# Second coupling call of a two-layer macaron kernel: three products in place of four for the first layer

## The chip, the cores and the metric

The kernel runs on the eight NeuronCores of one Trainium2 chip, one sequence of 2048 tokens by 1024 channels per core, with no traffic between cores. The metric is the device time of the slowest core, in microseconds (us). Engines are named as in the profile: PE (TensorE; PEld is its weight load), DVE (VectorE), ACT (ScalarE), POOL (GpSimd), SP (the queue that starts DMAs).

## The reference, cut to what matters

Layer 0 applies a coupling block, an attention, and the coupling block again; layer 1 has two ternary-weight feed-forward blocks and an attention. The change touches only the second coupling block:

```python
def _coupling_net(h, w1, b1, w2, b2, w3, b3, w4, b4):
    h = _gelu(h @ w1 + b1)
    h = _gelu(h @ w2 + b2)
    h = _gelu(h @ w3 + b3)
    return jax.nn.sigmoid(h @ w4 + b4)
def _twist(x):
    o_r, o_i, p_r, p_i = jnp.split(x, 4, axis=-1)
    return jnp.concatenate([p_r, -p_i, -o_r, o_i], axis=-1)
out = x
for _ in range(NUM_CYCLES):      # 3
    tf = _coupling_net(out, cn_w1, ...)
    combined = 0.7 * gf + 0.3 * tf          # gf: a small net on the mean over the sequence
    coupling = BASE_COUPLING + adaptive_range * (combined - 0.5) * 2.0
    out = out + coupling * _twist(out)
...
x = x + 0.5 * _L0_ffn_ref(_layernorm(x, axis=-1), ...)
```

Since `out` stays a u + b twist(u) with u the normalised input and a, b scalars per token, the first layer of all three cycles needs only two products per tile: W1 u and W1 twist(u).

## The kernel before

A core holds its sequence transposed, as four tiles t of 512 tokens; a tile of `u` is eight 128x512 chunks (channels 0 to 127 and so on), and a product of the first layer is eight matmuls, one per chunk, into one PSUM bank. `pe_ffn0` / `act_ffn0` / `dve_ffn0` write one coupling call on three engines; call "a" opens the program and call "b", the second, follows attention 0 (`*_attn0`). Every engine runs its list strictly in the order written; semaphores tie the lists together.

Call b, tile 0: `pe_l1` makes 16 groups (g 0 to 7: W1 u, g 8 to 15: W1 twist(u), whose negated parts `nub` DVE writes in `dve_nu`), eight matmuls each, over a ring of banks 0 to 2. DVE copies each group from PSUM to `Y0b` or `Y1b` (`dve_ev`, L734). Between the groups stand the layer norm of tile 3 (`ln_mean` L331, `ln_e2` L340) and, on ACT, its squares and the sums over tokens `act_gsum` (L563). Then `pe_gc` (L517) runs the small net.

The main loop has 12 steps y = 3t + k, t the tile and k the cycle. A step on PE: layer 2 (L606, 32 matmuls, each chunk c waits for ACT's `h1` of that chunk), one fill, layer 3 (L617, 8 matmuls), one fill, layer 4 (L625, 2 matmuls), then three fills (four at k = 2). A fill of call b is one group of eight matmuls of tile t + 1's first layer (`pe_fill`, L486), or at t = 3 a group of the next feed-forward layer (`pe_fc`, L1261, weights `wfcA`, which SP loads after the last first-layer product). On ACT a step is `h1` (L676, eight), `h2` (L682, four), `h3` (L689, two), the tanh `tT` (L699). On DVE it is two evictions, then, once `tT` is there, the coefficients (L808, L817 or L829) and for k = 0 and 1 the `mix` chunks (L814/L815, L825 to L827) that the next step's `h1` reads, then three evictions. At k = 2 DVE instead updates x: L845, L847, L850 to L854 and the last add L859, with four evictions strewn between them; the next step's `h1` reads the next tile's Y and waits for no mix. The evictions of the next tile but one stand behind this update in DVE's list.

POOL and SP only start DMAs there: POOL loads `cn1b` (W1, call b) at L866, `cn2` at L868 and the small net's weights at L426 to L429, the latter behind a wait for the last attention product.

## Time and profile before

| | us |
|---|---|
| median of 3 runs | 2583.71 |
| runs | 2582.24 to 2594.3 |
| the profiled execution | 2581.05 |
| its span, slowest of 8 cores (core 1) | 2580.0 |
| spans of the 8 cores | 2554.4 to 2580.0 |
| PE busy / DVE busy / ACT busy | 2346.3 / 1526.2 / 1290.4 |

The span runs from the first to the last instruction of core 1; the 1.05 us beside it are start and end. PE is busy 91% of it, and matmul rows show about 0.38 us each where back to back they start 0.216 us apart, so positions in the timeline say more than the busy sums. Call b's first layer runs from 695.8 to 924.5 us of the span.

### The profile page before, as it was taken

The numbers are of one execution on the slowest core, as the hardware profiler recorded it, in microseconds if no ns is written. First come the engines' busy times: TensorE is split into PE (matmuls) and PEld (weight loads), VectorE is DVE, ScalarE is ACT, GpSimd is POOL, SyncE is SP. The second block draws the span as 40 slices with busy tenths as digits, with TensorE's granted clock in tenths as the row PEclk, the third lists the DMA queues.
The fourth block names the chain that finished last, engine by engine and source line by source line (L and its number), as shares of the span: only waits on it lengthen the run. The fifth ranks groups of instructions, "written<-read, shape, count | busy, mean of one in ns | idle before, by whom it ended". The sixth has DMA issues, their size and how long they took to land.

```text
span 2580.0 us, 34493 instructions; the slowest of 8 cores (2554.4 to 2580.0 us)
## 1 busy us (share of the span) xinstructions
PE 2346.3 (91%) x11510; PEld 976.2 (38%) x11510; DVE 1526.2 (59%) x2380; ACT 1290.4 (50%) x1947; POOL 40.5 (2%) x65
## 2 busy tenths in 40 slices
PE   5788899899789999999999987897989989999999
PEld 1333344444334434444444322232222234444444
DVE  4478666786536779385756555454342247657583
ACT  4666554432455565162534233557778855344351
POOL 1000000000000000000000000000000000000000
PEclk9899999999899999999999989799999999999999
DMA  9366923566300022001120510101020030000000
GB/s 226 74 187 190 176 84 101 178 207 161 42 1 1 1 66 70 1 34 36 31 66 1 122 46 1 70 34 38 1 99 1 1 131 1 33 1 34 1 33 34
DMA packets 82938, 168.42 MB, mean 65 GB/s; under 512 B 5200, under 2 KB 30032, under 8 KB 82768
## 3 DMA queue, kind: packets, MB, share of 16 engines
q1 hardware_dynamic: 59472, 123.02, 14.7%
q0 software_dynamic: 23296, 43.19, 8.9%
q8 instruction: 100, 1.64, 0.3%
q14 instruction: 70, 0.57, 0.1%
HBM read 165.34 MB, written 27.26 MB: 75 GB/s over the span
## 4 chain that ended last, share of the span: by engine, by line
PE 75%; DVE 8%; ACT 7%; issue 5%; DMA 5%; DVEq 0%; ACTq 0%; SPq 0%; POOLq 0%
PE ps L1287 17%; PE ps L1261 16%; PE ps L486 6%; PE ps L606 5%; PE ps L1518 4%; PE ps L1673 3%; PE ps L1689 3%; PE ps L1553 2%; PE ps L1515 2%; PE ps L972 2%; PE ps L1695 2%; ACT p L1746 2%; PE ps L331 1%; PE ps L617 1%; PE ps L1016 1%
## 5 line engine op out<-in xcount | busy, mean ns | idle before, releaser
L1287 PE MATMUL ps<-h,wpr 128*128 128x512 bf16 x2048 | 449.8, 381 | 0.0
L1746 ACT ACTIVATE p<-ps,neg 128x1024 bf16<-128x1024 f32 (+1 forms) x320 | 300.0, 984 | 85.0 <-PE ps L1673 84.3
L1287 PEld LDWEIGHTS ps<-h,wpr 128*128 128x128 fp8e4 x2048 | 200.9, 98 | 246.3 <-issue 8.5
L1261 PE MATMUL ps<-u,wfcB 128*128 128x512 bf16 x1024 | 224.2, 381 | 5.2 <-ACT h L1310 5.2
L1261 PE MATMUL ps<-u,wfcA 128*128 128x512 bf16 x1024 | 224.9, 380 | 3.0 <-DMA wfcA<-wfcq 3.0
L1310 ACT ACTIVATE h<-ps 128x512 bf16<-128x512 f32 x256 | 152.5, 596 | 115.0 <-PE ps L1261 103.2
L1395 DVE SCALAR_TENSOR_TENSOR ft<-fmean,negc,ps 128x512 f32<-128x512 f32 x64 | 47.8, 747 | 251.1 <-PE ps L1287 226.9
L1354 DVE TENSOR_TENSOR acc<-acc,h 128x512 f32<-128x512 f32 x248 | 171.4, 691 | 29.4 <-ACT h L1310 9.8
L606 PE MATMUL ps<-h,cn 128*128 128x512 bf16 x768 | 178.7, 388 | 10.3 <-ACT h L676 9.5
L1359 DVE TENSOR_TENSOR acc<-acc,hsq 128x512 f32<-128x512 f32 x248 | 171.4, 691 | 0.3 <-issue 0.3
L1313 ACT ACTIVATE hsq<-h 128x512 bf16<-128x512 bf16 x256 | 161.7, 631 | 13.8 <-DVE acc L1359 6.0
L1673 PE MATMUL ps<-u,kT 64*128 64x512 bf16 (+3 forms) x640 | 116.1, 357 | 37.3 <-ACT p L1746 34.5
L1261 PEld LDWEIGHTS ps<-u,wfcB 128*128 128x128 fp8e4 x1024 | 100.5, 98 | 127.7 <-issue 8.4
L1261 PEld LDWEIGHTS ps<-u,wfcA 128*128 128x128 fp8e4 x1024 | 100.4, 98 | 124.6 <-issue 4.5
L1689 PE MATMUL ps<-p,v 128*64 128x512 bf16 (+3 forms) x640 | 121.5, 376 | 5.9 <-DVE p L1782 3.2
L486 PE MATMUL ps<-u,cn1a 128*128 128x512 bf16 x384 | 100.1, 396 | 18.1 <-DVE Y0a L734 7.2
L606 PEld LDWEIGHTS ps<-h,cn 128*128 128x128 bf16 x768 | 74.2, 99 | 111.8 <-issue 35.4
L1695 PE MATMUL ps<-p,mats 128*64 128x512 bf16 (+3 forms) x640 | 114.3, 353 | 1.0 <-DVE osum L1762 1.0
L676 ACT ACTIVATE h<-mix,vec 128x512 bf16<-128x512 bf16 x128 | 85.1, 715 | 43.1 <-DVE mix L827 31.4
L1574 ACT ACTIVATE raw<-ps,vec 128x512 bf16<-128x512 f32 x64 | 44.1, 689 | 122.8 <-PE ps L1518 120.7
L682 ACT ACTIVATE h<-ps,vec 128x512 bf16<-128x512 f32 x96 | 58.3, 690 | 80.5 <-PE ps L606 80.5
L1673 PEld LDWEIGHTS ps<-u,kT 64*128 64x128 bf16 x640 | 33.6, 93 | 165.8 <-issue 165.6
(266 smaller groups left out, 3283.0 us busy)
## 6 DMA issues: line engine op xcount, KB each, us to landing
qaA<-wprT SPq DMA_DIRECT2D x32, 512.0 KB, 8.4
qaD<-wfcT POOLq DMA_DIRECT2D x32, 512.0 KB, 8.3
qs<-wfcT SPq DMA_DIRECT2D x32, 512.0 KB, 4.9
qs<-wprT SPq DMA_DIRECT2D x32, 512.0 KB, 4.8
x<-xs_a SPq DMA_DIRECT2D x7, 2048.0 KB, 10.1
x<-xT SPq DMA_DIRECT2D x4, 2048.0 KB, 16.4
wpr<-wprq SPq DMA_DIRECT2D x2, 4096.0 KB, 16.4
xs_a<-x SPq DMA_DIRECT2D x4, 2048.0 KB, 7.8
```

What stands on the lines that cost most here:

```text
L486: i = T.matmul(b, w[:, c, g % 8 * 128:g % 8 * 128 + 128], src, start=(c == 0), stop=(c == 7))
L606: i = T.matmul(self.bank(3 + m), sb["cn2"][:, c, m * 128:m * 128 + 128], sb["h1"][:, c, :], start=(c == 0), stop=(c == 7))
L1261: i = T.matmul(self.bank(self.fbank(call, t, m)), self.wfc(m)[:, c, :], sb["u"][:, t % 2, c, :], start=(c == 0), stop=(c == 7))
L1287: i = T.matmul(self.bank(self.fbank(call, t, 32 + m)), sb["wpr"][:, c, m * 128:m * 128 + 128], self.hx(c), start=(c == 0), stop=(c == 31))
L1310: S.activation(self.hx(m), self.bank(self.fbank(call, t, m)), AF.Gelu).then_inc(*s["h"].up(call, t, m))
L1313: own(S.activation(sb["hsq"][:, m % 2], self.hx(m), AF.Square), s["h"]).then_inc(*s["hq"].up(call, t, m))
L1354: own(V.tensor_tensor(sb["acc1"], sb["acc1"], hm, ALU.add), s["a1"]).then_inc(*s["a1"].up(call, t, m))
L1359: own(V.tensor_tensor(sb["acc2"], sb["acc2"], sb["hsq"][:, m % 2], ALU.add), s["a2"]).then_inc(*s["a2"].up(call, t, m))
L1673: m = T.matmul(self.bank(i % 2 * 2 + h, c0), sb["kT"][hp, p, kb * 128:kb * 128 + 128], self.qo(t)[hp, p, c0:], start=True, stop=True)
L1689: T.matmul(self.bank(4, c0)[hp, :], sb["v"][:, kb, p * 128 + 64 * h:p * 128 + 64 * h + 64], sb["p1"][:, i % 4, h, c0:], start=first, stop= ...
L1695: m = T.matmul(self.bank(5, c0)[hp, :], sb["ones1"][:, 0:64], sb["p1"][:, i % 4, h, c0:], start=first, stop=last)
L1746: S.activation(sb["p1"][:, i % 4, :, c0:], src[:, :, c0:], AF.Exp, bias=sb["neg1"][:, t, p:p + 1], scale=0.125).then_inc(*s["p1"].up(i))
```

## The change

Split W1 and u by halves of their channels: with J = diag(1, -1) on a half's two quarters, `nub` becomes u_lo + J u_hi (two DVE tensor_tensor, `dve_nu`), and POOL rewrites the weights once (`pool_weights`, eight tensor_tensor of 128x2x512): `cn1s` = W_lo + W_hi J-wise, and the upper half of `cn1b` less (W_lo J). A unit m of a tile (`pe_l1b`, m = 0 to 7) is then three products of four matmuls, K1 from `nub`, P2 from u_hi, P3 from u_lo, in three banks; ACT copies K1 to SBUF in f32 (`act_k1`), and DVE makes chunk m = K1 + P2 and chunk m + 8 = K1 - P3 (`dve_evb`). At tile 0 two units alternate between banks 0 to 2 and 3 to 5; later tiles have banks 0 to 2 alone. The eight units are spread as `unit(g)` says: at k = 0 and 1 one after layer 2, one after layer 3, one after layer 4; at k = 2 one after layer 2, one after layer 3, none after layer 4. `nub` of tile 0 is made in attention 0, of tile t + 2 in step k = 2 ahead of the x update; the wait ahead of `wfcA` is now for the last eviction. The wait signals `xa1` to `xa4`, `xa8` of layer 1 are one signal `xa` with counts (not shown in the diff).

```diff
@@ -259,4 +259,6 @@
         at("nua", [128, 4, 512], BF16, so + 48 * K)
         at("nub", [128, 4, 512], BF16, so)
+        at("cn1s", [128, 4, 1024], BF16, so + 4 * K)
+        at("k1", [128, 2, 512], F32, so + 12 * K)
         at("cn2", [128, 8, 512], BF16, so + 64 * K)
         at("h1", [128, 8, 512], BF16, so + 72 * K)
@@ -415,4 +417,16 @@
             G.memset(sb["scal"][:, i:i + 1], v).then_inc(*s["eps"].up(i))
 
+    def pool_weights(self):
+
+        s, G, sb = self.s, self.G, self.sb
+        w, w3, f = sb["cn1b"], sb["cn1s"], s["gw"]
+        G.wait_ge(*s["cn1"].ge("b"))
+        for h in range(2):
+            c = slice(512 * h, 512 * h + 512)
+            G.tensor_tensor(w3[:, 0:2, c], w[:, 0:2, c], w[:, 4:6, c], ALU.add).then_inc(*f.up(h, 0))
+            G.tensor_tensor(w3[:, 2:4, c], w[:, 2:4, c], w[:, 6:8, c], ALU.subtract).then_inc(*f.up(h, 1))
+            own(G.tensor_tensor(w[:, 4:6, c], w[:, 4:6, c], w[:, 0:2, c], ALU.subtract), f).then_inc(*f.up(h, 2))
+            G.tensor_tensor(w[:, 6:8, c], w[:, 6:8, c], w[:, 2:4, c], ALU.add).then_inc(*f.up(h))
+
     def pool_ffn0(self, call):
         s, G, sb = self.s, self.G, self.sb
@@ -421,4 +435,6 @@
             G.dma_start(sb["cn2"], self.wsrc("cn_w2")).then_inc(*s["cn2"].dma(call))
         else:
+            G.wait_ge(*s["qout"].ge(63))
+            self.pool_weights()
             G.wait_ge(*s["pv"].ge(3, 7))
             G.wait_ge(*s["qst0"].ge(62))
@@ -456,5 +472,5 @@
             Q.dma_start(sb["x"][:, 3], self.tile("xT", 3)).then_inc(*s["xre"].dma())
         else:
-            Q.wait_ge(*s["l1"].ge("b", 63))
+            Q.wait_ge(*s["y"].ge("b", 63))
             Q.dma_start(sb["wfcA"], self.wsrc("wfcq")[:, :, 0:2048]).then_inc(*s["fw"].dma("a"))
             Q.wait_ge(*s["xup"].ge("b", 2))
@@ -487,4 +503,34 @@
         i.then_inc(*s["l1"].up(call, n))
 
+    def pe_l1b(self, t, m):
+
+        s, T, sb = self.s, self.T, self.sb
+        u, w, nu, w3 = sb["u"][:, t], sb["cn1b"], sb["nub"], sb["cn1s"]
+        n, o = 16 * t + m, 3 * (m % 2) if t == 0 else 0
+        col = slice(m * 128, m * 128 + 128)
+        if t == 0 and m == 0:
+            T.wait_ge(*s["gw"].ge(m // 4))
+            T.wait_ge(*s["exp"].ge(39))
+        if t == 0 and m == 1:
+            T.wait_ge(*s["pvt"].ge(3, 7))
+        if t == 0 and m == 4:
+            T.wait_ge(*s["gw"].ge(1))
+        if m == 0:
+            T.wait_ge(*s["lnu"].ge(("b", t)))
+            T.wait_ge(*s["nu"].ge("b", t))
+        if t == 0 and m >= 2:
+            T.wait_ge(*s["y"].ge("b", n + 6))
+        elif t:
+            T.wait_ge(*s["y"].ge("b", n + 7 if m else n - 1))
+        for c in range(4):
+            i = T.matmul(self.bank(o), w[:, c, col], nu[:, c, :], start=(c == 0), stop=(c == 3))
+        i.then_inc(*s["l1k"].up(t, m))
+        for c in range(4):
+            i = T.matmul(self.bank(o + 1), w[:, 4 + c, col], u[:, 4 + c, :], start=(c == 0), stop=(c == 3))
+        i.then_inc(*s["l1"].up("b", n))
+        for c in range(4):
+            i = T.matmul(self.bank(o + 2), w3[:, c, col], u[:, c, :], start=(c == 0), stop=(c == 3))
+        i.then_inc(*s["l1"].up("b", n + 8))
+
     def pe_wvo(self, g):
         s, T, sb = self.s, self.T, self.sb
@@ -499,5 +545,14 @@
         i.then_inc(*s["l1"].up("a", n))
 
+    def unit(self, g):
+
+        k, j = min(g // 5, 2), g - 5 * min(g // 5, 2)
+        return 3 * k + j if j < 3 and 3 * k + j < 8 else None
+
     def pe_fill(self, call, t, g):
+        if call == "b" and t < 3:
+            if self.unit(g) is not None:
+                self.pe_l1b(t + 1, self.unit(g))
+            return
         if t < 3:
             self.pe_l1(call, t + 1, g)
@@ -553,10 +608,17 @@
         V.wait_ge(f.sem, f.n)
 
-    def act_gsum(self, call, t, junk):
+    def act_k1(self, t, m):
+        s, S, sb = self.s, self.S, self.sb
+        S.wait_ge(*s["l1k"].ge(t, m))
+        if t or m >= 2:
+            S.wait_ge(*s["y"].ge("b", 16 * t + m + 6 if m >= 2 else 16 * t - 2 + m))
+        S.activation(sb["k1"][:, m % 2, :], self.bank(3 * (m % 2) if t == 0 else 0), AF.Identity).then_inc(*s["k1"].up(t, m))
+
+    def act_gsum(self, call, t, junk, chunks=range(8)):
         s, S, sb = self.s, self.S, self.sb
         nj = junk.shape[1]
         S.wait_ge(*s["lnu"].ge((call, t)))
         g = s["gacc"]
-        for c in range(8):
+        for c in chunks:
             if c % nj == 0 and g.n:
                 S.wait_ge(g.sem, g.n)
@@ -580,8 +642,15 @@
             i.then_inc(*s["lnmean"].up(("a", 0)))
             self.ln_e2(("a", 0), 7)
-        for g in range(16):
+        for m in range(8 if call == "b" else 0):
+            self.pe_l1b(0, m)
+            if m == 0:
+                T.wait_ge(*s["lnvar"].ge(("b", 2)))
+                self.ln_mean(("b", 3), sb["u"][:, 3], 7)
+            if m == 1:
+                self.ln_e2(("b", 3), 7)
+        for g in range(16 if call == "a" else 0):
             self.pe_l1(call, 0, g)
-            t = g // 4 + 1 if call == "a" else 3
-            if (call == "a" and g < 12) or (call == "b" and g < 4):
+            t = g // 4 + 1
+            if g < 12:
                 if g % 4 == 1:
                     T.wait_ge(*s["lnvar"].ge((call, t - 1)))
@@ -592,5 +661,5 @@
         T.wait_ge(*s["cn2"].ge(call))
         if call == "b":
-            T.wait_ge(*s["pvt"].ge(3, 7))
+            T.wait_ge(*s["y"].ge("b", 15))
             T.wait_ge(*s["rl"].ge(3))
         for t in range(4):
@@ -656,7 +725,17 @@
         else:
             S.wait_ge(*s["radd"].ge(3, 7))
-            self.ln_act1(("b", 3), sb["x"][:, 3], 7, ("b", 2))
+            self.ln_act0(("b", 3), sb["x"][:, 3], ("b", 2))
+            self.act_k1(0, 0)
+            self.ln_act1c(("b", 3), 7, ("b", 2))
+            self.act_k1(0, 1)
+            self.ln_act1b(("b", 3), sb["x"][:, 3])
+            self.act_k1(0, 2)
             self.ln_act2(("b", 3))
-        self.act_gsum(call, 3, sb["junk"])
+            for m in range(3, 7):
+                self.act_k1(0, m)
+                self.act_gsum(call, 3, sb["junk"], (2 * m - 6, 2 * m - 5))
+            self.act_k1(0, 7)
+        if call == "a":
+            self.act_gsum(call, 3, sb["junk"])
         self.act_gc(call)
         for t in range(4):
@@ -681,4 +760,7 @@
                     S.wait_ge(*s["l2"].ge(call, y, m))
                     S.activation(sb["h2"][:, m, :], self.bank(3 + m), AF.Gelu, bias=sb["cn_b2"][:, m:m + 1]).then_inc(*s["h2"].up(call, y, m))
+                b3 = call == "b" and t < 3
+                if b3:
+                    self.act_k1(t + 1, 3 * k)
                 if f1:
                     self.act_fc("a", 0, 5 * k)
@@ -688,4 +770,6 @@
                     S.wait_ge(*s["l3"].ge(call, y, m))
                     S.activation(sb["h3"][:, m, :], self.bank(3 + m), AF.Gelu, bias=sb["cn_b3"][:, m:m + 1]).then_inc(*s["h3"].up(call, y, m))
+                if b3:
+                    self.act_k1(t + 1, 3 * k + 1)
                 if f1:
                     self.act_fc("a", 0, 5 * k + 1)
@@ -698,4 +782,6 @@
                     S.wait_ge(*s["gs"].ge())
                 S.activation(sb["tT"], self.bank(5), AF.Tanh, bias=sb["scal"][:, 1:2], scale=0.5).then_inc(*s["tz"].up(call, y))
+                if b3 and k < 2:
+                    self.act_k1(t + 1, 3 * k + 2)
                 if call == "b" and y == 6:
                     S.wait_ge(*s["xup"].ge("b", 0))
@@ -718,4 +804,8 @@
         V.wait_ge(*s["lnu"].ge((call, t)))
         u, nu = sb["u"][:, t], sb["nu" + call]
+        if call == "b":
+            V.tensor_tensor(nu[:, 0:2, :], u[:, 0:2, :], u[:, 4:6, :], ALU.add).then_inc(*s["nu"].up(call, t, 0))
+            V.tensor_tensor(nu[:, 2:4, :], u[:, 2:4, :], u[:, 6:8, :], ALU.subtract).then_inc(*s["nu"].up(call, t))
+            return
         V.tensor_scalar(nu[:, 0:2, :], u[:, 6:8, :], -1.0, None, ALU.mult).then_inc(*s["nu"].up(call, t, 0))
         V.tensor_scalar(nu[:, 2:4, :], u[:, 0:2, :], -1.0, None, ALU.mult).then_inc(*s["nu"].up(call, t))
@@ -728,4 +818,7 @@
                 V.wait_ge(*s["xup"].ge("b", 2))
             return self.dve_fc("a", 0, g)
+        if call == "b":
+            m = self.unit(g)
+            return self.dve_evb(t, m) if m is not None else None
         if g == 0 and t >= 2:
             V.wait_ge(*s["xup"].ge(call, t - 2))
@@ -734,4 +827,17 @@
         V.tensor_copy(dst, self.bank(n % 3)).then_inc(*s["y"].up(call, n))
 
+    def dve_evb(self, t, m):
+        s, V, sb = self.s, self.V, self.sb
+        n, o = 16 * t + m, 3 * (m % 2) if t == 0 else 0
+        Y = sb[f"Y{t % 2}b"]
+        if m == 0 and t >= 2:
+            V.wait_ge(*s["xup"].ge("b", t - 2))
+        k1 = sb["k1"][:, m % 2, :]
+        V.wait_ge(*s["k1"].ge(t, m))
+        V.wait_ge(*s["l1"].ge("b", n))
+        V.tensor_tensor(Y[:, m, :], k1, self.bank(o + 1), ALU.add).then_inc(*s["y"].up("b", n))
+        V.wait_ge(*s["l1"].ge("b", n + 8))
+        V.tensor_tensor(Y[:, m + 8, :], k1, self.bank(o + 2), ALU.subtract).then_inc(*s["y"].up("b", n + 8))
+
     def dve_q(self, n):
         s, V, sb = self.s, self.V, self.sb
@@ -767,13 +873,11 @@
                     self.ln_dve2(("a", t), u[:, t])
         else:
-            V.wait_ge(*s["qout"].ge(63))
-            self.dve_nu("b", 0)
             V.wait_ge(*s["radd"].ge(3, 7))
             self.ln_cast(("b", 3), x[:, 3], u[:, 3])
-            for g in range(16):
-                self.dve_ev("b", 0, g)
-                if g == 3:
+            for m in range(8):
+                self.dve_evb(0, m)
+                if m == 1:
                     self.ln_dve1(("b", 3), u[:, 3], 7)
-                if g == 5:
+                if m == 2:
                     self.ln_dve2(("b", 3), u[:, 3])
         self.dve_gx(call)
@@ -785,5 +889,5 @@
             for k in range(3):
                 y = 3 * t + k
-                if k == 0 and t < 3:
+                if k == 0 and t < (3 if call == "a" else 1):
                     self.dve_nu(call, t + 1)
                 elif k == 0 and call == "a":
@@ -798,4 +902,6 @@
                 self.dve_ev(call, t + 1, 5 * k)
                 self.dve_ev(call, t + 1, 5 * k + 1)
+                if call == "b" and k == 2 and t < 2:
+                    self.dve_nu(call, t + 2)
                 if call == "b" and y == 7:
                     V.wait_ge(*s["xup"].ge("b", 0))
@@ -1185,4 +1291,7 @@
                     if m in (2, 5, 7):
                         self.ln_dve2(("b", k), u[:, k])
+                    if m == 2:
+                        V.wait_ge(*s["qout"].ge(63))
+                        self.dve_nu("b", 0)
 
 
@@ -1242,5 +1351,5 @@
         if call == "a" and t == 0:
             if m < 3:
-                T.wait_ge(*s["y"].ge("b", 61 + m))
+                T.wait_ge(*s["y"].ge("b", 63))
             elif m < 16:
                 T.wait_ge(*s["h"].ge("a", 0, m - 3))
@@ -1817,9 +1926,9 @@
         Q.wait_ge(*s["xsb"].ge())
         Q.wait_ge(*s["xst3"].ge("a"))
-        Q.dma_start(x0, self.tile("xs_a", 3)).then_inc(*s["xa4"].dma())
+        Q.dma_start(x0, self.tile("xs_a", 3)).then_inc(*s["xa"].dma(4))
         Q.wait_ge(*s["rot"].ge(2, 15))
         Q.dma_start(sb["cs"], self.d["rope"].ap()[:, 3]).then_inc(*s["cs"].dma(3))
         Q.wait_ge(*s["lnE2"].ge(("q", 3)))
-        Q.dma_start(x0, self.tile("xs_b", 0)).then_inc(*s["xa8"].dma())
+        Q.dma_start(x0, self.tile("xs_b", 0)).then_inc(*s["xa"].dma(8))
         Q.wait_ge(*s["kg"].ge(3, 23))
         for t, n in ((1, "xa5"), (2, "xa6"), (3, "xa7")):
```

PE's list from layer 4 of step y = 2 (k = 2 of tile 0) on. Before, up to the first fill of y = 3:

```order
L625 MATMUL ps<-h_92,w4r 128x512 x2
L486 MATMUL ps<-u,cn1b 128x512 x2
L486 MATMUL ps<-nub,cn1b 128x512 x4
L486 MATMUL ps<-u,cn1b 128x512 x4
L486 MATMUL ps<-nub,cn1b 128x512 x4
L486 MATMUL ps<-u,cn1b 128x512 x4
L486 MATMUL ps<-nub,cn1b 128x512 x4
L486 MATMUL ps<-u,cn1b 128x512 x4
L486 MATMUL ps<-nub,cn1b 128x512 x4
L486 MATMUL ps<-u,cn1b 128x512 x2
L606 MATMUL ps<-h_85,cn_84 128x512 x32
L486 MATMUL ps<-u,cn1b 128x512 x8
```

and now, up to layer 4 of y = 3 (L675 layer 2, L686 layer 3, L694 layer 4):

```order
L694 MATMUL ps<-h_94,w4r 128x512 x2
L675 MATMUL ps<-h_87,cn_86 128x512 x32
L526 MATMUL ps<-nub,cn1b 128x512 x4
L529 MATMUL ps<-u,cn1b 128x512 x4
L532 MATMUL ps<-u,cn1s 128x512 x4
L686 MATMUL ps<-h_89,cn_93 128x512 x8
L526 MATMUL ps<-nub,cn1b 128x512 x4
L529 MATMUL ps<-u,cn1b 128x512 x4
L532 MATMUL ps<-u,cn1s 128x512 x4
L694 MATMUL ps<-h_94,w4r 128x512 x2
```

The four groups (32 matmuls) that stood between layer 4 and the next layer 2 at k = 2 are gone; each fill between the layers grew from eight matmuls to twelve. At k = 0 and 1 one unit stands behind layer 4 in place of three groups.

DVE's list at the x update at the end of y = 2. Before:

```order
L734 CAST Y1b<-ps 128x512
L847 TENSOR_TENSOR Y0b<-u,b_99 128x4096
L734 CAST Y1b<-ps 128x512
L850 TENSOR_TENSOR Y0b<-Y0b 128x1024
L851 TENSOR_TENSOR Y0b<-Y0b 128x1024
L734 CAST Y1b<-ps 128x512
L853 TENSOR_TENSOR Y0b<-Y0b 128x1024
L854 TENSOR_TENSOR Y0b<-Y0b 128x1024
L859 TENSOR_TENSOR x<-x,Y0b 128x4096
L720 TENSOR_SCALAR nub<-u 128x1024
L721 TENSOR_SCALAR nub<-u 128x1024
L734 CAST Y0b<-ps 128x512 x2
```

now, ahead of and in the update (`nub` of tile 2, the coefficients, the products):

```order
L807 TENSOR_TENSOR nub<-u 128x1024
L808 TENSOR_TENSOR nub<-u 128x1024
L935 TENSOR_SCALAR c_97<-tT,gs 128x512
L936 TENSOR_TENSOR ct<-c_97,b_101 128x512
L937 TENSOR_TENSOR c_98<-c_97,a_100 128x512
L938 SCALAR_TENSOR_TENSOR a_100<-a_100,ct 128x512
L939 SCALAR_TENSOR_TENSOR b_101<-b_101,c_98 128x512
L951 TENSOR_TENSOR Y0b<-u,a_100 128x4096
L953 TENSOR_TENSOR Y0b<-u,b_101 128x4096
L956 TENSOR_TENSOR Y0b<-Y0b 128x1024
L957 TENSOR_TENSOR Y0b<-Y0b 128x1024
L959 TENSOR_TENSOR Y0b<-Y0b 128x1024
```

and its end, with the first evictions of tile 2 (`k_85` is the copy of K1):

```order
L960 TENSOR_TENSOR Y0b<-Y0b 128x1024
L965 TENSOR_TENSOR x<-x,Y0b 128x4096
L838 TENSOR_TENSOR Y0b<-k_85,ps 128x512
L840 TENSOR_TENSOR Y0b<-k_85,ps 128x512
L838 TENSOR_TENSOR Y0b<-k_85,ps 128x512
L840 TENSOR_TENSOR Y0b<-k_85,ps 128x512
L914 TENSOR_SCALAR c_97<-tT,gs 128x512
```

The evictions strewn through the update have gone ahead of it, and so have the two rows of `nub`; the first evictions of the next tile but one still stand behind the add to x, now two instructions for a unit.

## Rows read from the trace of the kernel before

**Rows 1.** Stretches of core 1: busy us (instructions) of PE, PEld, DVE, ACT, POOL, then clock, DMA, GB/s.
```profile
695.80:748.18 52.38, 35.93 (x189) 15.54 (x187) 26.12 (x34) 26.75 (x68) 3.09 (x4) 0.86 0.23 32
805.71:861.76 56.05, 55.46 (x256) 24.56 (x254) 39.43 (x56) 28.75 (x45) 0.00 (x0) 1.00 0.00 1
```
**Rows 2.** Chain that ended last: start us, us, what; tile 0, small net, wait for wfcA.
```profile
720.00 20.88 PE ps L486 x96
...
742.62 0.95 PE ps L517 x32
...
924.95 9.54 DMA wfcA<-wfcq
```
**Rows 3.** Timeline, step y = 3 (k = 0): start us, us, instruction [idle before].
```profile
812.46 1.89 PE L486 MATMUL ps<-u,cn1b 128*128 128x512 bf16 x8
...
818.38 0.69 ACT L699 ACTIVATE tT<-ps,scal 128x512 bf16<-128x512 f32 x1 [1.16 <-PE ps L625]
...
821.28 2.67 ACT L676 ACTIVATE h<-mix,vec 128x512 bf16<-128x512 bf16 x4 [2.21 <-DVE mix L815]
...
823.25 7.07 PE L606 MATMUL ps<-h,cn 128*128 128x512 bf16 x32
```
**Rows 4.** Timeline, step y = 4 (k = 1), from ACT's h2 on.
```profile
829.77 2.43 ACT L682 ACTIVATE h<-ps,vec 128x512 bf16<-128x512 f32 x4 [2.87 <-PE ps L606]
...
830.15 1.89 PE L486 MATMUL ps<-u,cn1b 128*128 128x512 bf16 x8
...
836.08 0.69 ACT L699 ACTIVATE tT<-ps,scal 128x512 bf16<-128x512 f32 x1 [1.16 <-PE ps L625]
...
840.70 1.34 ACT L676 ACTIVATE h<-mix,vec 128x512 bf16<-128x512 bf16 x2 [3.93 <-DVE mix L827]
...
841.57 7.67 PE L606 MATMUL ps<-h,cn 128*128 128x512 bf16 x32 [0.46 <-ACT h L676]
```
**Rows 5.** Timeline, step y = 5 (k = 2), up to layer 2 of y = 6.
```profile
849.08 0.59 PE L486 MATMUL ps<-u,cn1b 128*128 128x512 bf16 x2
...
855.01 0.69 ACT L699 ACTIVATE tT<-ps,scal 128x512 bf16<-128x512 f32 x1 [1.16 <-PE ps L625]
...
861.60 4.70 PE L606 MATMUL ps<-h,cn 128*128 128x512 bf16 x21
```
**Rows 6.** Timeline of DVE: start and last add of x's update at y = 2; evictions.
```profile
799.76 0.41 DVE L829 TENSOR_SCALAR c<-tT,gs 128x512 bf16<-128x512 bf16 x1 [0.58 <-ACT tT L699]
...
811.73 4.42 DVE L859 TENSOR_TENSOR x<-x,Y0b 128x4096 f32<-128x4096 f32 x1
...
825.38 1.88 DVE L734 CAST Y0b<-ps 128x512 bf16<-128x512 f32 x3
```
**Rows 7.** Timeline of PE after a short and a longer idle time.
```profile
922.99 0.59 PE L486 MATMUL ps<-u,cn1b 128*128 128x512 bf16 x2 [1.50 <-DVE Y1b L734]
...
934.73 3.15 PE L1261 MATMUL ps<-u,wfcA 128*128 128x512 bf16 x8 [2.95 <-DMA wfcA<-wfcq]
...
937.67 2.36 PE L617 MATMUL ps<-h,cn 128*128 128x512 bf16 x8
```
**Rows 8.** Timeline, from step y = 7 to y = 9.
```profile
903.32 7.37 PE L606 MATMUL ps<-h,cn 128*128 128x512 bf16 x32
...
910.53 0.59 PE L486 MATMUL ps<-u,cn1b 128*128 128x512 bf16 x2
...
916.46 0.69 ACT L699 ACTIVATE tT<-ps,scal 128x512 bf16<-128x512 f32 x1 [1.16 <-PE ps L625]
...
921.16 5.02 ACT L676 ACTIVATE h<-Y1b,vec 128x512 bf16<-128x512 bf16 x8
...
941.60 0.59 PE L625 MATMUL ps<-h,w4r 128*128 128x512 bf16 x2
```
**Rows 9.** Timeline of ACT: a copy of one bank.
```profile
715.32 0.58 ACT L365 ACTIVATE var<-ps 128x512 f32<-128x512 f32 x1
```
**Rows 10.** Timeline of POOL: its one idle stretch there.
```profile
696.68 0.87 POOL L426 DMA_DIRECT2D gc<-gc_w  x1 [50.22 <-PE ps L1016]
```

14 lines of the change are left out of this document (7 added, 7 removed), and 2 rows, old and new, of the table SIGS.

## Prediction

> **What bounds the kernel now.** I read the busy shares first: PE is busy 91% of the span, DVE 59%, ACT 50%, and the stretches of the second coupling call say more than that: one tile's three steps (805.71 to 861.76) take 56.05 us with PE busy for 55.46 of them and the clock granted in full, 2.4 GHz; the opening (695.8 to 748.18) has PE busy 35.93 of 52.38 us at a mean of 0.86 [rows 1]. So the main loop is bound by PE, and the opening partly by others. The chain of waits says the same: 96 matmuls in a row, 20.88 us, end tile 0's first layer, and a DMA of 9.54 us is waited for where the feed-forward layer begins [rows 2]. But a step is also a chain through all engines (layer 2, h2, layer 3, h3, layer 4, tanh, DVE's coefficients and mix, h1, layer 2), and the fills stand in it as much as beside it: those ahead of layer 4 delay the tanh, those behind it cover the tanh's way back. The timeline rows of three steps show this [rows 3 to 5].
>
> **What is removed.** Per tile 128 matmuls become 96. From the chain one costs 20.88/96 = 0.2175 us, so the four tiles hold 128 x 0.2175 = 27.8 us less of PE work. That would be the gain if PE never waited. It will wait, so I walk the steps. S is the start of the first fill behind layer 2; a unit of 12 matmuls takes 2.6 us, a fill of 8 took 1.73.
>
> **A step's head, all steps.** Before, S to tanh is 818.38 - 812.46 = 5.92 us [rows 3]. Two fills grow by 0.87 us each: tanh at S + 7.65. A copy of K1 is priced by ACT's copy of one bank, 0.58 us [rows 9], an eviction with the f32 operand by DVE's evictions, 1.88/3 = 0.63 us [rows 6]. Unit 2 needs unit 1's last eviction (one set of three banks): h2 ends at S + 2.1 [rows 4], the copy and two evictions at S + 3.9, and layer 3 at S + 4.3, so that wait costs nothing; after layer 4 the same wait costs 0.4 us, behind which nothing hangs at k = 1 and 2.
>
> **k = 0** (y = 0): tanh to h1 is 2.90 us [rows 3], h1 to layer 2 is 841.57 - 840.70 = 0.87 [rows 4]; layer 2 at S + 7.65 + 3.77 = 11.42, where it was 823.25 - 812.46 = 10.79. A layer 2 that starts out of idle time takes longer, 903.32 to 910.53 against 823.25 to 830.15, 0.3 us [rows 3, 4, 8], of which I take half: **+0.8**. The longer fills ahead of layer 4 cost more than the shorter ones behind it give.
>
> **k = 1** (y = 1, 4): tanh to layer 2 took 5.49 us and was already bare [rows 4]; the whole 1.73 us lands on the path. PE is idle for 2.7 us there (unit over at S + 10.4, layer 2 at 13.1). What such a gap does to the clock: after 1.50 us idle eight matmuls ran on at 0.216 us apart; after 2.95 us the next eight took 3.15 and the following eight 2.36, 1.7 us more than 2 x 1.89, the mark of 1.2 GHz [rows 7]. Layer 2 here is paced by DVE's mix (7.67 against 7.07 us), which hides part: I take 1.0, between 0 and 1.7. **+2.7 each.**
>
> **k = 2** (y = 2, 5): nothing stands behind layer 4. The tanh (0.69 in its row, some 0.6 to the next instruction) and 0.87 for the first h1 bring layer 2 to S + 9.11 where it was 861.60 - 849.08 = 12.52 [rows 5]. With the 0.15 of an idle start **-3.3 each**, idle 1.6 us. h1 reads Y, not mix, so this step can gain.
>
> **The new wait** (y = 3, 6). DVE's update of x: from the coefficient to the end of the last add 799.76 to 811.73 + 4.35 = 16.3 us, four evictions within (2.4): 13.9 [rows 6]. Now unit 7's evictions end at S + 7.65 and the two rows of `nub` (priced as 128x1024 DVE work, 0.6 each) push the coefficient to S + 8.9: the update ends at S + 22.8. The next S is S + 9.11 + 7.07 (layer 2 [rows 3]) = 16.2, so unit 0 of the next tile is evicted at new S + 6.7 to 8.0, and unit 1, in PE's list ahead of layer 4, starts at 8.0 in place of 4.3: 3.6 us idle, and the 1.7 us of a slow restart [rows 7]. Before, a ring of three banks let three fills pass the update. Layer 2 at 16.8 for 10.79: **+6.2** for y = 3; y = 6 has two squares of the next norm between K1's copy and h1, 0.7 more: **+6.9**.
>
> **y = 7 to 9.** y = 7 waits for a norm (S at 886.2 to layer 2 at 903.32 [rows 8]), whose cast and mean stand behind the same tanh: -0.1, 0. y = 8: tanh to h1 4.70 us (the norm's Ln and Exp), so layer 2 at S + 7.65 + 4.70 + 0.87 = 13.2 for 14.2: -1.0 [rows 8]. `wfcA` is now asked for at S + 7.7, ahead of layer 2, and its 9.54 us [rows 2] end with it; h3 of y = 9 then waits for ACT's first feed-forward chunk, which waits for the update of x (S + 24.6), so layer 4 comes at S + 27.4 where it was 941.60 - 910.53 = 31.07. Both together **-3.7**.
>
> **The opening.** Behind `ln_e2` 96 matmuls become 72: 24 x 0.2175 = -5.2. Two copies of K1 ahead of ACT's last squares (0.58 each, one of them partly in a gap) +0.6, waits for evictions between units 4 and 6 +0.2, and the last eviction is one either way. The small net (742.62 [rows 2]) starts 4.4 to 4.8 earlier: I take **-4.8**. The cast ahead of the mean also loses `nub`, which moves into attention 0, into a gap of DVE there.
>
> **POOL.** Eight additions of 128x1024 lie in its idle stretch of 50.2 us [rows 10]. No row shows POOL adding. By DVE's rows one lies between 0.63 (half the elements) and 4.42 us (four times the elements) [rows 6]; I take 1.3 by elements, and even 4.42 gives 35 us, which ends ahead of the first unit. Cost 0; if each held DVE up for as long, 8 x 1.3 = 10 us. The Trainium skill (GPSIMD Engine Reference, Performance versus the Vector engine) has 2.6 cycles an element at 1.2 GHz for a two-input add: an estimate of 2.2 us each, 18 us in all, and the sum would be the same.
>
> **Sum.** 0.8 + 2 x 2.7 - 2 x 3.3 + 6.2 + 6.9 - 0.1 - 3.7 - 4.8 = **+4.1 us**. On the profiled execution's own 2581.05 that is 2585.1; the median lies 2.66 above it, 2583.71, so I forecast **2587.8**, 0.16% slower, which is within the 0.5% (13 us) that a measurement of this kernel can tell from no change. PE work of 27.8 us goes and comes back as waits.
>
> **Rivals.**
>
> *A, faster: the update of x doesn't stand in the way.* If DVE reaches unit 0 in time (the update starts earlier, or PE runs layer 3 and 4 late enough), y = 3 and 6 cost 0.8 each in place of 13.1: -7.4, 2576; with the clock terms gone too, -9.4. For it: DVE is busy 39.4 of 56 us [rows 1]. Against: the order is fixed and the sum above has DVE without a gap. Only if the waits at k = 1 vanish as well does it pass 13 us; the end of that line is 2583.7 - 27.8 = 2556.
>
> *B, slower: the clock.* The opening, with gaps, had 0.86 as its mean [rows 1]. If the loop's new gaps (one per step, 0.9 to 3.6 us) bring steps y = 0 to 8 to that, their PE work of 3 x 55.46 - 96 x 0.2175 = 145.5 us [rows 1, 2] takes 145.5 x (1/0.86 - 1) = 23.7 us more, less the 5.4 of clock already in the sum: 2583.7 + 4.1 + 18.3 = 2606. It passes 0.5% from a mean clock of about 0.91 down. Against: a gap of 1.5 us left no mark [rows 7], and only four of the new gaps are longer than 2 us.
>
> *C, slower: POOL's additions hold DVE.* In the idle stretch of POOL, DVE's norms and `radd` stand on the path. At 10 us the time is 2583.7 + 14 = 2598; at nothing, the forecast. It decides from 9 us. Beside it stands a rule of the Trainium skill (SBUF — State Buffer, Who interferes with whom): a DVE instruction with two SBUF inputs and a GpSimd one that reads SBUF exclude each other for a whole instruction. No row here shows both at work.
>
> *D: nothing moves,* the removed products were covered and the new waits are too: 2584.
>
> **Chances.** Forecast with D 0.62; A 0.17, of which 0.06 is beyond 0.5%; B 0.12, of which 0.08 beyond; C 0.09, of which 0.06 beyond. So faster 0.06, same 0.80, slower 0.14. The range reaches below to A with its clock terms gone (2583.7 - 9.4 = 2574.3, and 1 us for the roundings of the steps: 2573), and above past C (2598) into B, 5 us of it: 2603.
>
> **What would show it.** Right: layer 2 of y = 1 and 4 starts 13 us behind S and those of y = 2 and 5 at 9 us; PE idle 3.6 us ahead of unit 1 at y = 3 and 6, released by DVE's eviction; `wfcA` no longer waited for; 96 matmuls a tile; the small net 4 to 5 us earlier. Wrong: unit 1 of y = 3 starting right behind layer 3 (A); the clock below 0.91 from y = 0 to 8 (B); DVE rows of 128x4096 longer than 2.3 us while POOL adds (C); a step whose tanh is not at S + 7.65.

## The result, and the profile after

The changed kernel takes **2601.27 us** (median of 7 runs, 2598.43 the fastest) where the kernel before took 2584.18 in the same session: ratio **1.0063, 95% interval 1.0043 to 1.0082**, so 16 us slower. The forecast was 2587.8 (0.16% slower); the result lies in its range of 2573 to 2603, but on the side to which "slower by over 0.5%" had given 0.14.

The profiled execution is the one of 2598.43 us (span 2597.4, core 6). The cores begin the second coupling call at times that differ by 19 us (26 in the kernel before), so I compare stretches, each a mean over the eight cores from their timelines. "Stretch A" runs from POOL's issue of `cn_w2` to the first unit of the first layer, "B" from there to layer 2 of y = 0, "C" from there to the first matmul of the feed-forward layer, "D" from there to the end. In some executions of any of these kernels the cores of one die run longer at a lower granted clock: ratios and intervals leave such executions out, the medians of all runs do not (so a median can lie above what its ratio says), and stretches are read on the cores that were not disturbed.

| us, mean of 8 cores | A | B | C | D | A to D |
|---|---|---|---|---|---|
| before | 52.6 | 53.2 | 186.1 | 1644.9 | 1936.8 |
| the change | 59.8 | 48.4 | 198.7 | 1645.5 | 1952.4 |
| difference | +7.2 | -4.8 | +12.6 | +0.6 | +15.6 |

And from layer 2 to layer 2, step by step (the column is the step y that it spans):

| us, mean | 0 | 1 | 2 | 3 | 4 | 5 | 6 | 7 | 8 | 9 |
|---|---|---|---|---|---|---|---|---|---|---|
| before | 19.4 | 18.3 | 20.0 | 17.7 | 18.3 | 20.0 | 17.7 | 24.0 | 21.4 | 21.4 |
| the change | 20.0 | 20.0 | 17.3 | 25.2 | 20.0 | 16.6 | 25.7 | 24.7 | 20.4 | 20.3 |

**Stretches.** The windows that answer to [rows 1], on core 6: the opening, and the three steps from S of y = 3 to S of y = 6.
```profile
705.52:754.54 49.02, 31.24 (x156) 12.93 (x154) 25.07 (x32) 30.88 (x76) 3.14 (x4) 0.83 0.25 34
818.90:881.00 62.10, 51.77 (x224) 21.70 (x223) 40.36 (x56) 32.91 (x54) 0.00 (x0) 0.95 0.00 1
```
PE has 224 matmuls for 256, and 51.77 us of work for 55.46, yet the tile takes 62.1 us for 56.05: PE now idles for 10.3 of them, and its clock is 0.95, no longer in full.

**The new wait.** PE in step y = 3, to read beside [rows 3]: layer 2, unit 0 (three rows, its first shown), unit 1, layer 4, layer 2 of the next step.
```profile
812.17 7.07 PE L675 MATMUL ps<-h,cn 128*128 128x512 bf16 x32 [1.59 <-ACT h L755]
819.08 1.03 PE L526 MATMUL ps<-nub,cn1b 128*128 128x512 bf16 x4
...
828.11 1.87 PE L526 MATMUL ps<-nub,cn1b 128*128 128x512 bf16 x4 [4.56 <-DVE Y0b L840]
829.77 1.91 PE L529 MATMUL ps<-u,cn1b 128*128 128x512 bf16 x4
831.48 1.79 PE L532 MATMUL ps<-u,cn1s 128*128 128x512 bf16 x4
833.11 0.60 PE L694 MATMUL ps<-h,w4r 128*128 128x512 bf16 x2
...
837.61 4.69 PE L675 MATMUL ps<-h,cn 128*128 128x512 bf16 x21 [0.30 <-ACT h L755]
```
DVE behind it, answering to [rows 6]: the coefficient, the last add of the update of x, and the two evictions of unit 0 for which PE waits.
```profile
812.06 0.41 DVE L935 TENSOR_SCALAR c<-tT,gs 128x512 bf16<-128x512 bf16 x1
...
822.02 4.42 DVE L965 TENSOR_TENSOR x<-x,Y0b 128x4096 f32<-128x4096 f32 x1
826.68 0.69 DVE L838 TENSOR_TENSOR Y0b<-k,ps 128x512 bf16<-128x512 f32 x1 [0.24 <-DVE x L965]
827.29 0.68 DVE L840 TENSOR_TENSOR Y0b<-k,ps 128x512 bf16<-128x512 f32 x1
```
PE stands for 4.56 us, and its next 12 matmuls take 5.0 us (828.11 to 833.11) where 2.6 is their time at 2.4 GHz: the granted clock over them is 0.51, close to 1.2 GHz.

**The other steps.** PE and the tanh in y = 4 and 5, beside [rows 4] and [rows 5]:
```profile
844.52 1.03 PE L526 MATMUL ps<-nub,cn1b 128*128 128x512 bf16 x4
...
857.65 7.68 PE L675 MATMUL ps<-h,cn 128*128 128x512 bf16 x32 [2.37 <-ACT h L755]
865.17 1.03 PE L526 MATMUL ps<-nub,cn1b 128*128 128x512 bf16 x4
...
874.26 7.07 PE L675 MATMUL ps<-h,cn 128*128 128x512 bf16 x32 [1.59 <-ACT h L755]
```
```profile
852.17 0.69 ACT L783 ACTIVATE tT<-ps,scal 128x512 bf16<-128x512 f32 x1 [1.54 <-PE ps L694]
...
872.82 0.69 ACT L783 ACTIVATE tT<-ps,scal 128x512 bf16<-128x512 f32 x1 [1.54 <-PE ps L694]
```
Both tanh stand at S + 7.65 (852.17 - 844.52, 872.82 - 865.17); layer 2 at S + 13.13 and S + 9.09; PE idles 2.37 and 1.59 us ahead of it, where 2.7 and 1.6 were expected.

**POOL and DVE.** POOL's eight additions, where [rows 10] showed it idle:
```profile
648.24 2.13 POOL L426 TENSOR_TENSOR cn1s<-cn1b 128x1024 bf16<-128x1024 bf16 x1
650.32 2.13 POOL L427 TENSOR_TENSOR cn1s<-cn1b 128x1024 bf16<-128x1024 bf16 x1
652.52 4.06 POOL L428 TENSOR_TENSOR cn1b<-cn1b 128x1024 bf16<-128x1024 bf16 x1
656.54 4.16 POOL L429 TENSOR_TENSOR cn1b<-cn1b 128x1024 bf16<-128x1024 bf16 x1
...
669.85 2.57 POOL L429 TENSOR_TENSOR cn1b<-cn1b 128x1024 bf16<-128x1024 bf16 x1
```
DVE in the same stretch: three casts of x, two adds to x, the two products of a norm.
```profile
645.45 13.28 DVE L384 CAST u<-x 128x4096 bf16<-128x4096 f32 x3
658.65 0.68 DVE L1284 TENSOR_TENSOR pt<-ps,rv 128x512 bf16<-128x512 f32 x1
659.37 1.89 DVE L1286 TENSOR_TENSOR x<-x,pt 128x512 f32<-128x512 f32 x1
...
661.89 1.89 DVE L1286 TENSOR_TENSOR x<-x,pt 128x512 f32<-128x512 f32 x1
...
663.71 4.20 DVE L389 TENSOR_TENSOR u<-u,mub 128x4096 bf16<-128x4096 bf16 x1
...
670.37 4.21 DVE L396 TENSOR_TENSOR u<-u,rstd 128x4096 bf16<-128x4096 bf16 x1
```
The same operations in the kernel before, on core 1 (timeline of DVE):
```profile
643.69 7.06 DVE L382 CAST u<-x 128x4096 bf16<-128x4096 f32 x3
651.25 0.69 DVE L1178 TENSOR_TENSOR pt<-ps,rv 128x512 bf16<-128x512 f32 x1 [0.51 <-PE ps L1016]
651.98 0.69 DVE L1180 TENSOR_TENSOR x<-x,pt 128x512 f32<-128x512 f32 x1
657.66 0.69 DVE L1178 TENSOR_TENSOR pt<-ps,rv 128x512 bf16<-128x512 f32 x1 [4.99 <-PE ps L1016]
...
658.99 2.28 DVE L387 TENSOR_TENSOR u<-u,mub 128x4096 bf16<-128x4096 bf16 x1
```
A cast grows from 2.35 to 4.43 us, the norm's product from 2.28 to 4.20, the add to x from 0.69 to 1.89; each by about the length of one addition on POOL (2.13) or less. The row that reads one input from PSUM (`pt`) stays at 0.68. Three of POOL's own additions grow from 2.13 to between 4.05 and 4.16, three to 2.56 or 2.57. The two engines take turns, a whole instruction each. That is the rule that the prediction named, for two inputs, from the Trainium skill (SBUF — State Buffer, Who interferes with whom), and which holds there for a cast in its fast form too: such a DVE instruction and a GpSimd one that reads SBUF exclude each other for a whole instruction. The trace agrees, the casts included. The Trainium skill's figure for an add (GPSIMD Engine Reference, Performance versus the Vector engine) gave an estimate of 2.2 us; the row has 2.13.

What this does to PE, at the sums of the norms of the next two tiles. First the change, core 6, then the kernel before, core 1:
```profile
668.79 3.57 PE L333 MATMUL ps<-u,mats 128*128 128x512 bf16 x8 [6.35 <-DVE var L391]
...
687.16 1.89 PE L333 MATMUL ps<-u,mats 128*128 128x512 bf16 x8 [1.45 <-DVE var L391]
```
```profile
662.13 1.89 PE L331 MATMUL ps<-u,mats 128*128 128x512 bf16 x8 [1.45 <-DVE var L389]
...
678.34 1.89 PE L331 MATMUL ps<-u,mats 128*128 128x512 bf16 x8 [1.45 <-DVE var L389]
```
Up to the first of these rows DVE's instructions are 10.5 us longer (three casts 6.2, two adds to x 2.4, one product 1.9). Before, DVE stood idle for 5.5 us on the same way (0.51 + 4.99), which leaves 5.0; PE's wait for DVE grows by 4.9, from 1.45 to 6.35. The other 2.2 us come behind it (687.16 - 668.79 = 18.37 for 678.34 - 662.13 = 16.21): the eight matmuls after the idle time take 3.57 us for 1.89, at a granted clock of 0.50. So of the 7 us some 5 are PE's wait for DVE, and most of the rest is TensorE's slow clock after it.

**y = 7 to 9**, answering to [rows 8]: the first unit of y = 8, layer 2, the feed-forward block and layer 4 of y = 9.
```profile
931.89 1.03 PE L526 MATMUL ps<-nub,cn1b 128*128 128x512 bf16 x4
...
945.11 9.01 PE L675 MATMUL ps<-h,cn 128*128 128x512 bf16 x32 [5.71 <-ACT h L755]
953.95 1.89 PE L1370 MATMUL ps<-u,wfcA 128*128 128x512 bf16 x8
...
959.13 0.76 PE L694 MATMUL ps<-h,w4r 128*128 128x512 bf16 x2
```
`wfcA` is no longer waited for, and layer 4 of y = 9 starts 27.24 us behind S of y = 8. Layer 2 of y = 9, after 5.71 us of idle, takes 9.01 us for 7.07.

### The profile page after: what moved, and what is told of

Same layout as the page of the kernel before. It is cut to its first block, busy times and chain, and to the rows that moved or that the text cites. A ratio compares the mean times of both kernels' runs of the same rounds, so it can differ in the third digit from the quotient of the medians.

```text
span 2597.4 us, 34345 instructions; the slowest of 8 cores (2575.1 to 2597.4 us)
## 1 busy us (share of the span) xinstructions
PE 2328.1 (90%) x11382; PEld 965.1 (37%) x11382; DVE 1541.1 (59%) x2380; ACT 1303.7 (50%) x1979; POOL 64.6 (2%) x73
## 4 chain that ended last, share of the span: by engine, by line
PE 73%; DVE 10%; ACT 7%; issue 5%; DMA 5%; DVEq 0%; ACTq 0%; SPq 0%; POOLq 0%
PE ps L1396 17%; PE ps L1370 16%; PE ps L675 5%; PE ps L1627 4%; PE ps L1782 3%; PE ps L1798 3%; PE ps L502 2%; PE ps L1662 2%; PE ps L1624 2%; PE ps L1078 2%; PE ps L1804 2%; ACT p L1855 2%; PE ps L1122 1%; PE ps L333 1%; PE ps L686 1%
## 5 line engine op out<-in xcount | busy, mean ns | idle before, releaser
L1396 PEld LDWEIGHTS ps<-h,wpr 128*128 128x128 fp8e4 x2048 | 200.9, 98 | 246.1 <-issue 8.1
L675 PE MATMUL ps<-h,cn 128*128 128x512 bf16 x768 | 179.9, 391 | 24.7 <-ACT h L755 24.0
L1422 ACT ACTIVATE hsq<-h 128x512 bf16<-128x512 bf16 x256 | 161.2, 630 | 13.9 <-DVE acc L1468 6.0
L675 PEld LDWEIGHTS ps<-h,cn 128*128 128x128 bf16 x768 | 74.7, 100 | 127.7 <-issue 49.1
L502 PE MATMUL ps<-u,cn1a 128*128 128x512 bf16 x384 | 100.5, 397 | 19.4 <-DVE Y1a L827 8.2
L342 PE MATMUL ps<-sq,mats 128*128 128x512 bf16 x192 | 59.1, 415 | 41.8 <-ACT sq L375 26.8
L1007 DVE SCALAR_TENSOR_TENSOR qo<-qs,qt,ql 128x1024 fp8e4<-128x1024 f32 x64 | 82.2, 1284 | 22.3 <-DMA wprq<-qo 12.8
```

Of the source, the lines that this page charges most:

```text
L502: i = T.matmul(b, w[:, c, g % 8 * 128:g % 8 * 128 + 128], src, start=(c == 0), stop=(c == 7))
L675: i = T.matmul(self.bank(3 + m), sb["cn2"][:, c, m * 128:m * 128 + 128], sb["h1"][:, c, :], start=(c == 0), stop=(c == 7))
L1396: i = T.matmul(self.bank(self.fbank(call, t, 32 + m)), sb["wpr"][:, c, m * 128:m * 128 + 128], self.hx(c), start=(c == 0), stop=(c == 31))
L1422: own(S.activation(sb["hsq"][:, m % 2], self.hx(m), AF.Square), s["h"]).then_inc(*s["hq"].up(call, t, m))
```

## The experiments

The main theory after the result: the 15.6 us are three things. POOL's additions cost 7 us through DVE (taken as nothing in the sum); the update of x stands in the way for 15 us at y = 3 and 6; the other step terms are as walked. The rivals: that the loss in stretch A comes from something else that moved, that it isn't the update which PE waits for, and that the clock carries the loop's loss.

**e1: the change without the additions.** `cn1s` is loaded by a DMA from `cn_w1`, and `cn1b` isn't changed; the sums of the weights are left out, so the first layer computes with other weights.
```diff
-        for h in range(2):
-            c = slice(512 * h, 512 * h + 512)
-            G.tensor_tensor(w3[:, 0:2, c], w[:, 0:2, c], w[:, 4:6, c], ALU.add).then_inc(*f.up(h, 0))
...
+        G.dma_start(w3, self.wsrc("cn_w1")[:, 0:4]).then_inc(*f.dma(0))
+        f.new[(1,)] = f.n
```


> The changed kernel without POOL's eight additions: cn1s is filled by one DMA of the raw first half of W1 and cn1b stays as loaded, so the first layer's products have wrong weights and the same durations. Theory (POOL's additions hold DVE): from the cn2 load to the first unit 52.5 us as before, in place of 59.8; the whole 7 us under the changed kernel, about +9 on the kernel before. Rival (the stretch is longer because of nub in attention 0, 1.2 us of DVE, or of another order there): the stretch stays at 59 to 60 and the time at +16.

**e2: the kernel before, with the eight additions.** They write to memory that nothing reads; the rest is the kernel before, but for SP's request for `wfcA`, which now waits for the additions too (over long before it).
```diff
+            G.wait_ge(*s["qout"].ge(63))
+            G.wait_ge(*s["cn1"].ge("b"))
...
+                G.tensor_tensor(w3[:, 0:2, c], w[:, 0:2, c], w[:, 4:6, c], ALU.add).then_inc(*f.up("w", h, 0))
+                G.tensor_tensor(w3[:, 2:4, c], w[:, 2:4, c], w[:, 6:8, c], ALU.subtract).then_inc(*f.up("w", h, 1))
...
```


> The kernel before with POOL's eight additions put in at the same place, their sums written to unused memory: the output is the reference's. Theory: +7 us on the kernel before (ratio 1.003), the three casts to u at 4.4 us each in place of 2.4, u minus mub at 4.2 in place of 2.3. Rival (the additions cost only together with the moved nub or the changed wait): below +2 us.

Measured, e1: 2594.04 us (median of all runs), ratio to the kernel before 1.002 (1.0004 to 1.0036); stretch A 52.6, A to D 1943.7, which is 8.7 less than the change (7.2 of them in A, the rest spread over B, C and D). e2: 2587.62, ratio 1.0014 (1.0003 to 1.0025); A 59.7, A to D 1943.0, 6.2 more than the kernel before, each of its other stretches within 0.6. Its casts take 4.43 us and its product 4.20, as the theory had it, and on core 0 PE waits 6.33 us for DVE where the change has 6.35. In the program's time the theory of e2 misses: a ratio of 1.003 was expected, and 1.0014 is 3.6 us, half of what stretch A shows. Taking the additions out gives 7.2 us back in stretch A, putting them into the old kernel costs 7.1 there: the loss of stretch A is the additions, and nothing else that the change moved.

**e4: the last add of the update split.** Computes the same.
```diff
...
-                    V.tensor_tensor(xt, xt, m1, ALU.add).then_inc(*s["xup"].up(call, t))
+                    if call == "b" and t < 2:
+                        V.tensor_tensor(xt[:, 0:2, :], xt[:, 0:2, :], m1[:, 0:2, :], ALU.add).then_inc(*up.up(call, t, 6))
+                        V.wait_ge(up.sem, up.n)
+                        self.dve_evb(t + 2, 0)
+                        V.tensor_tensor(xt[:, 2:8, :], xt[:, 2:8, :], m1[:, 2:8, :], ALU.add).then_inc(*s["xup"].up(call, t))
```


> The changed kernel with the add to x cut in two (chunks 0 and 1, then the rest) and unit 0's two evictions of the next tile but one between them. Theory (at y = 3 and 6 PE waits for those evictions, which stand behind the update): layer 2 to layer 2 at y = 3 and 6 falls from 25.4 and 25.7 us by 4 to 5.5 each, so 8 to 11 us under the changed kernel, +5 to +8 on the one before. Rival (the longer fills and the clock make these steps long): they stay within 1 us, the time too.

**e5: the additions later**, behind tile 1's norm. Computes the same.
```diff
             G.wait_ge(*s["qout"].ge(63))
+            G.wait_ge(*s["lnu"].ge(("b", 1)))
             self.pool_weights()
```


> The changed kernel with POOL's additions held until the norm of tile 1 is done, where DVE has its longest idle time (11 us for PE). Theory (they cost only where they meet DVE's two-input work): 5 to 7 us of the 7.3 come back, the cn2 load to the first unit 53 to 55 us. Rival (they cost wherever they are, or the first unit now waits for them): the stretch at 59 or more.

Measured, e4: 2588.95, ratio 1.0021 (1.001 to 1.0031); y = 3 21.0 us (from 25.2), y = 6 22.0 (from 25.7), stretch C 192.0 (from 198.7), A to D 1946.4. PE's timeline in y = 3 of e4, core 6, follows: unit 1 starts after 1.36 us of idle in place of 4.56, on the same eviction's release, and runs at full clock; the next wait shows behind it, for the second part of the add.
```profile
817.45 1.02 PE L526 MATMUL ps<-nub,cn1b 128*128 128x512 bf16 x4 [1.36 <-DVE Y0b L840]
818.31 1.03 PE L529 MATMUL ps<-u,cn1b 128*128 128x512 bf16 x4
819.18 1.03 PE L532 MATMUL ps<-u,cn1s 128*128 128x512 bf16 x4
820.04 0.59 PE L694 MATMUL ps<-h,w4r 128*128 128x512 bf16 x2
822.60 1.02 PE L526 MATMUL ps<-nub,cn1b 128*128 128x512 bf16 x4 [1.97 <-DVE Y0b L840]
```
So the wait at y = 3 and 6 is the update's. The gain is less than the 8 to 11 us expected: y = 3 gives 4.2 and y = 6 3.7, and y = 5 takes 0.8 back (17.4 for 16.6), where layer 2, after the same 2.37 us of idle time, now takes 8.75 us on six cores. e5: 2590.31, ratio 1.0038 (1.0027 to 1.005); A is back at 52.7, B grows by 1.3 to 49.7, A to D 1946.9. On core 6 seven of POOL's eight additions now take 2.11 or 2.12 us and one 2.62.

**e6: e4 and e5 together.**

> The changed kernel with both earlier edits: POOL's additions wait for tile 1's norm, and the last add of the update of x is split, with unit 0 of tile t+2 evicted between its parts. Leaves nothing out. From the end of the second call's weights (issue of cn_w2) to the end of the program, mean of the cores, before took 1936.8 us and the change 1952.4; the late additions alone 1946.9, the split alone 1946.4. Theory (the two costs lie in different stretches and add up): 1952.4 - 5.5 - 6.0 = 1940.9, within 1.5 us, a ratio of 1.001 to 1.003 to the kernel before. Rival 1 (the time saved in front is lost again at the first wait behind, as the loop waits for something else that comes at its own time): 1945 to 1947, no better than either alone. Rival 2 (the program's end is set by the core that starts last, whatever these do): ratio as with either alone, 1.002 to 1.004, with the segment at 1941.

Measured: ratio 1.0 (0.9987 to 1.0013), below the 1.001 to 1.003 expected. On cores 4 to 7 A to D takes 1940.3, where the sum of the two gains had said 1940.9. The costs add up. With both mended, the change takes as long as the kernel before: 27.8 us of PE work less, and nothing gained.

**e7: the products issued one by one.** On top of e6: in each step three products behind layer 2, two behind layer 3, three behind layer 4; each bank waited for alone.
```diff
+    def slot(self, k, j):
+        """products of step k behind layer 2 (j = 0), layer 3 (1), layer 4 (2)"""
+        a = 8 * k
+        return (range(a, a + 3), range(a + 3, a + 5), range(a + 5, a + 8))[j]
...
-                self.pe_fill(call, t, g)
+                    for p in self.slot(k, 0):
+                        self.pe_prod(t + 1, p)
```


> e6 and one thing more: the products of tiles 1 to 3 are issued one by one, three behind layer 2, two behind layer 3, three behind layer 4 in every step (24 products in three steps), where the change had whole units of three, 3 + 3 + 3 in the first two steps and 3 + 3 + 0 in the third. Each of the three banks is waited for alone. Computes the same. Theory (the steps are chains, and the fills ahead of layer 4 stand in them): S to the tanh is 5.9 + 0.87 for the 12th matmul block behind layer 2 and nothing behind layer 3, so steps of k = 0 and 1 are 0.9 us shorter than in the change at the head and the part behind layer 4 covers the tanh's way back as it does with the change; the third step gets three products behind layer 4, and is 1.7 to 2.6 us longer at the tail and 0.9 shorter at the head. Per tile against before (3 x 18.6 = 55.9): 52.5 to 54, so the loop of y = 0 to 8 takes 6 to 10 us less than before; with the opening (-3.5 to -4.8) the segment from cn_w2's issue to the end takes 1925 to 1930 where before took 1936.8, ratio 0.9945 to 0.997. Rival (the loop is held by DVE, whose evictions and mix come in a fixed order, so a finer order on PE meets the same waits): layer 2 intervals as in e6, ratio 1.001 to 1.003.

Measured: 2586.5, ratio 1.0016 (1.0004 to 1.0027), A to D 1939.8. The theory (a ratio of 0.9945 to 0.997) failed: no gain over e6. Steps y = 0 to 9 were 19.8, 19.2, 17.6, 20.5, 21.1, 17.4, 20.2, 25.7, 21.6, 21.6. y = 1 is the 0.8 shorter that it should be; the third steps y = 2 and 5 are 0.3 and 0.8 longer than in the change, and the loop's end 3.5 (25.7 + 21.6 + 21.6, against 65.4 in the change), because the last tile's products, and the request for `wfcA` behind them, come late. In y = 3 the coefficient waits on DVE behind the second part of the add; layer 2 of y = 4, behind the idle time that this leaves, takes 10.0 us on two cores (on core 1 at a granted clock of 0.70) and 8.5 to 8.7 on the others. Two timelines of e7, core 1, DVE and then PE:
```profile
801.23 3.35 DVE L1050 TENSOR_TENSOR x<-x,Y0b 128x3072 f32<-128x3072 f32 x1
804.50 0.68 DVE L906 TENSOR_TENSOR Y0b<-k,ps 128x512 bf16<-128x512 f32 x1
805.10 0.41 DVE L982 TENSOR_SCALAR c<-tT,gs 128x512 bf16<-128x512 bf16 x1
```
```profile
808.05 10.01 PE L717 MATMUL ps<-h,cn 128*128 128x512 bf16 x32 [1.71 <-ACT h L810]
```

**e8: the rest of the add moved behind the mix.** On top of e7; and the last tile's products stand as in the change.
```diff
+                if call == "b" and y in (3, 6):
+                    xt, m1 = x[:, t - 1], sb[f"Y{1 - t % 2}b"]
+                    V.tensor_tensor(xt[:, 2:8, :], xt[:, 2:8, :], m1[:, 2:8, :], ALU.add).then_inc(*s["xup"].up(call, t - 1))
...
+        if t == 3:
+            a = 9 * k + 3 * j
+            return range(a, a + 3 if k < 2 or j < 2 else a)
```


> The kernel with single products (e7) and two things more: the rest of the add of x (six chunks, 3.35 us) is moved behind the coefficient and mix of the next tile's first step, and the last tile's products are placed as in the change (3 + 3 + 3, 3 + 3 + 3, 3 + 3 + 0), so that the last eviction comes early again. Computes the same. Theory (in e7 the coefficient of y = 3 and 6 waited behind that add, from 803.16 to 805.1, and a product behind it; y = 7 to 9 were longer than in the change because the last products came late): layer 2 to layer 2 over y = 3 and y = 6 1.5 to 2.5 us less than e7's 20.5 and 20.2, y = 4 less by up to 1.1 (its layer 2 took 10.0 us after 1.7 us of idle), y = 7 to 9 back to 24.7, 20.4, 20.3 from 25.7, 21.6, 21.6; in all 7 to 9 us less than e7, so 1931 to 1933 from cn_w2's issue to the end, where before took 1936.8; ratio 0.997 to 0.999. Rival (the chain through PE and ACT holds those steps, and DVE's wait only stood beside it): y = 3 and 6 as in e7, 1936 to 1939, ratio 1.000 to 1.0015.

Measured: **2574.96 us, ratio 0.9971 (0.9953 to 0.9989)**, 0.3% less than the kernel before and, by the two ratios, 0.9% less than the change. y = 3 18.7, y = 6 19.3, y = 4 20.0, y = 7 to 9 24.0, 20.4, 20.3; stretch C 184.3 for the 186.1 of before and the 198.7 of the change. On cores 0, 1 and 4 to 7, A to D is 1929.7, somewhat below the 1931 to 1933 of its theory and 7.1 less than the kernel before, which fits the ratio. y = 7 is 0.7 better than expected. DVE's timeline in y = 3, core 0, has the coefficient first and the add behind the mix:
```profile
833.84 0.41 DVE L985 TENSOR_SCALAR c<-tT,gs 128x512 bf16<-128x512 bf16 x1 [0.58 <-ACT tT L841]
...
840.04 3.35 DVE L1013 TENSOR_TENSOR x<-x,Y0b 128x3072 f32<-128x3072 f32 x1
```

**e9 and e10: PE kept at work.** A product ahead of PE's idle time is computed three times over; e9 on top of e8 in y = 1, 3, 4, 6 and 7, e10 on the change itself, in unit 5 alone (y = 1, 4, 7). The edit of e10:
```diff
-        for c in range(4):
+        for c in list(range(4)) * (3 if t and m == 5 else 1):
             i = T.matmul(self.bank(o + 2), w3[:, c, col], u[:, c, :], start=(c == 0), stop=(c == 3))
```


> e8, with the last product behind layer 4 computed three times over (8 more matmuls, 1.7 us, the same sums again) in the steps y = 1, 3, 4, 6 and 7, where PE is otherwise idle for 2 to 3 us ahead of the next layer 2. Theory of the clock (idle time of 2 us and more costs the layer 2 behind it 1.1 to 2.9 us: 8.5 to 10.0 us where 7.07, or 7.68 paced by the mix, is the least): those layer 2 rows fall to 7.07 to 7.7 on all cores, 3 to 5 us less than e8 in all. Rival 1 (the slow layer 2 isn't owed to the idle time, or 1 us of it is enough): the rows stay as in e8, no change in the segment. Rival 2 (the repeated product's eviction comes later, and with it the bank for the next fill): each such step 0.5 to 1 us longer, 3 to 5 us more than e8.

> The changed kernel, with the third product of unit 5 (the last ahead of PE's idle time in y = 1, 4 and 7) of tiles 1 to 3 computed three times over (8 more matmuls, 1.7 us, the same sums). It asks for the clock term of the sum by itself, which was +1.0 at y = 1 and 4. In the change, layer 2 of y = 2 took 8.75 us on five cores and 7.68 on three, that of y = 5 7.68 on all. Theory of the sum (the gap of 2.4 us costs about 1 us each time): the segment from layer 2 of y = 0 to the feed-forward layer, 198.7 us, falls by 1 to 2. Rival (only the mix paces that layer 2; the 8.75 was chance): 198.1 to 198.7 everywhere, layer 2 of y = 2 at 7.68 on all or some cores.

Measured, e9: 2578.57, ratio 0.9988 (0.9977 to 0.9999). On the step after y = 1 the theory held: layer 2 of y = 2, after 1.50 us of idle for 3.10, took 7.55 us on all eight cores for 8.47 to 8.76 in e8, and y = 2 16.4 for 17.6. At y = 3, 4 and 6 there was nothing to win (within 0.3 us), and at y = 7 1.7 us were lost (25.7 for 24.0): the repeated product stands ahead of the norm's sums of squares there. e10: y = 2 16.6 on all eight cores (17.7 on five of eight in the change), y = 5 16.6 as before, and y = 7 26.6 for 24.7, the norm's mean standing behind unit 5. Stretch C 200.9, ratio 1.0074 (1.0055 to 1.0092). Both of its expectations for stretch C miss: the gap of 2.4 us costs 1.1 us at y = 2 on some cores and nothing at y = 5, and what the repetition gives at one step it takes at another. Nor does e10 alone show that the repetition made y = 2 short: how many cores are slow there differs between runs in which PE's list up to that step is the same (five in the change, three in e1, four in e4, one in e5). It is e9 against e8, eight cores against none, that shows it.

## Why the prediction was right or wrong

Its sum said +4.1 us; stretches A to D say +15.6. Term by term:

| term | predicted | measured |
|---|---|---|
| POOL's additions | 0 | +7.2 |
| the opening | -4.8 | -4.8 |
| y = 0 | +0.8 | +0.6 |
| y = 1, 4: chain | +3.4 | +3.4 |
| y = 1, 4: clock | +2.0 | +0.7 (within y = 2) |
| y = 2, 5 | -6.6 | -6.8 |
| y = 3 | +6.2 | +7.5 |
| y = 6 | +6.9 | +8.0 |
| y = 7 | -0.1 | +0.7 |
| y = 8, 9 | -3.7 | -2.1 |
| not in the sum | | +1.2 |

The measured clock term is the excess of y = 2 over y = 5 (17.3 - 16.6), which is layer 2 of y = 2 at 8.75 us on five cores; in e5, with the same loop, it was 0.1.

**The step that failed: "Cost 0" for POOL's additions.** The prediction had the rule and a length (1.3 us by its own price, 2.2 by the Trainium skill, 2.13 in the row), wrote both down, and priced the additions at nothing because they ended ahead of the first unit. It asked whether POOL is in time, and that was never the question: the additions hold DVE, and DVE's casts and norms stand on the path of the last attention block. Rival C was this mechanism, at 10 us; stretch A gives 7.1 to 7.2 in e1 and e2. Its total of 2598 was near the result's 2601 in part by luck: its 10 us were eight lengths of 1.3, each too short, with DVE's idle time not taken off and the slow clock behind the wait left out; they came out 2.8 us too high, and the other terms of the sum together 4.3 us too low. That the forecast of 2587.8 has the result in its range is owed to the room left for C and B, not to its sum. That DVE works through casts and two-input operations in that stretch, and that they stand on the path, could be read in the trace of before.

**The mechanism was right, its size off: y = 3 and 6.** The wait is where the prediction put it, on the release that it named (e4). It said 3.6 us of idle; the row has 4.56: the update takes 14.4 us from the coefficient to the add's end (812.06 to 826.44) where 13.9 was set, the coefficient itself was 0.1 late, S 0.2 early, and from the add to unit 1 went 1.7 us for 1.4. And 12 matmuls after the idle lost 2.4 us of clock, not 1.7. Together 1.7 us at S + 16.8, and layer 2 stands at S + 18.5.

**The opening: its -4.8 is in part luck.** The small net starts 41.6 to 41.7 us after the first unit on three cores and 43.4 to 43.5 on five (46.8 to 48.6 before); -4.8 is the difference of the means. On core 6, one of the five, the 12 matmuls behind the norm's last sums (729.87 to 734.52) take 4.65 us for 2.6, at a granted clock of 0.55. The sum had no such term.

**The other walked steps held to 0.2 us** in where layer 2 and layer 4 start: tanh at S + 7.65, layer 2 at S + 13.13 (13.1) and S + 9.09 (9.11), at y = 8 at S + 13.22 (13.2); layer 4 of y = 9 at S + 27.24 (27.4). There all durations stood in rows and the order was fixed.

**Where the sum erred around it.** y = 8, 9: core 1, from which the rows came, had y = 9 at 23.0 us for the wait on `wfcA`, and four other cores at 19.8 to 20.1 without it; the gain was right for that core (20.3 now) and half as large in the mean. y = 7: the norm's mean now stands behind unit 5, and the first sum of squares comes at S + 14.33 (921.24 - 906.91) where it came at S + 13.66; e10 shows that y = 7 hangs on that place.

**The rivals.** A is out: unit 1 of y = 3 waited. B is out as the main cause: the clock in y = 3 to 5 was 0.95, not 0.86, and at y = 3 its loss follows the update's wait (with e4, which shortens that wait, the 12 matmuls behind it run at full clock). C happened, beside the forecast. D is out in the change. e6, with both costs mended, has D's time (ratio 1.0), but not by D's mechanism: its waits are still there, and y = 3 takes 21.0 us for 17.7.

## What to carry to other kernels

An addition put on an idle engine isn't free because it ends in time: look at what the other engines do meanwhile, instruction by instruction, and if one of them shares its way to SBUF, lengthen each of its instructions that meets an addition by up to the length of one, and take off the time that it stood idle on the way (10.5 - 5.5 us here); what is left is the wait, and TensorE's slow clock behind a long wait comes on top. Where a loop is a chain through all engines, taking work out of the filler gains only what stands in the chain; place the rest anew (e8) or gain nothing (e6). And a long elementwise update whose result nobody needs soon goes behind the short operations that the next step waits for, in parts if need be.

## What the runs showed of the hardware

POOL and DVE stretch each other by whole instructions: 128x1024 bf16 adds on POOL, 2.13 us alone, took up to 4.16 beside DVE's casts and products from SBUF, and those took 4.43 for 2.35 (cast of 128x4096) and 4.20 for 2.28; a DVE row with one input in PSUM, 0.68, was untouched. Eight such adds, 17 us of POOL's time if alone, made their stretch 7.1 to 7.2 us longer; where they met almost no such work of DVE (e5), stretch A was back at 52.7.

The clock after idle time is less regular than the prediction had it. Layer 2 of y = 2 after an idle of 2.38 us took 8.75 us on five cores and 7.68 on three, that of y = 5 after 2.37 us 7.68 on all. In e8 an idle time of 3.10 us stood ahead of both: 8.47 to 8.76 us at y = 2, 7.67 or 7.68 at y = 5. In e7, core 1, layer 2 of y = 4 took 10.01 us after three idle times of 1.09, 1.28 and 1.71 us, one soon after the other. After 4.56 us, 12 matmuls took 5.0 us for 2.6. What decides between them no run here shows.
